# Gates batch by batch, bias additions over 128 rows, and context keys in rows of their own

### Which function is being tuned?

```python
# first feed-forward
h = relu(einsum('bsh,oh->bso', x, gate_w1) + gate_b1)
g = (einsum('bso,eo->bse', h, gate_w2) + gate_b2).mean(axis=1)
mW1 = W1 + einsum('be,efh->bfh', g, TW1)
mb1 = b1 + g @ Tb1
mW2 = W2 + einsum('be,ehf->bhf', g, TW2)
mb2 = b2 + g @ Tb2
out = einsum('bsf,bhf->bsh', gelu(einsum('bsh,bfh->bsf', x, mW1) + mb1[:, None, :]), mW2) + mb2[:, None, :]
# second attention, 16 heads of 16
k = concatenate([extra_k, k], axis=2); v = concatenate([extra_v, v], axis=2)
out = softmax(einsum('bhnd,bhmd->bhnm', q * scale, k)) @ v
```

### What was edited?

The hidden products of the gate run for one batch at a time, through three banks; VectorE instead of ScalarE copies the transposed rows, and ScalarE sums the hidden rows in the pass that computes them (`accum_out`). The `ones` and `bias2` of the bias products have 128 rows, those beyond the ninth of bias2 zero, in place of 9. Fillers of `keep_warm` move: six ahead of the gate and one for each of the first bias products go, and one stands ahead of each of the first two merges. Casts and differences of the keys go to other places in the chunks, at most one to a chunk and engine, and the second store of keys goes behind a chunk's loads. The context keys get rows of 384 columns (8 zeros ahead of them, stored with them), and the 112 own keys a buffer of their own, so that each product for the maximum is made in two, and the scores of the last part need no padding.

```diff
@@ -19,8 +19,9 @@
 KD = D // P
 BT = B * T
 CHUNK = 125
-SK = S2 + 1
-NKEY = SK + T
+FIRST = 8
+SK = FIRST + S2 + 1
+NKEY = SK - FIRST + T
 EPS = 1e-5
 
 
...
@@ -154,13 +153,12 @@
 def pad_keys(w, k_t):
 
     w.nc.gpsimd.memset(k_t[0:ROWS_MAX, :, 0:FIRST], 0.0)
-    return w.nc.gpsimd.memset(k_t[0:ROWS_MAX, :, KPAD - P + T:KPAD], 0.0)
 
 
 def load_keys(w, eng, b, k_t):
 
     for row, n in ((0, 2), (2, 3), (5, 1)):
-        eng.dma_start(k_t[row * DH:(row + n) * DH, :, FIRST:FIRST + SK],
+        eng.dma_start(k_t[row * DH:(row + n) * DH],
                       w.k_parts[b, 0:n].rearrange("q (d g) (r s) -> (q d) (g r) s", d=DH, r=2)).then_inc(w.k_in[b], 16)
 
 
@@ -174,6 +172,7 @@
     w.gate1, w.gate2, w.gate2_rep = (m.rearrange("p (k n) -> p k n", k=KD) for m in (gate1, gate2, gate2_rep))
     w.packed_biases = sb("packed_biases", [E + 1, D + 1])
     w.tb2, w.gate2_b = split_columns(w.packed_biases, D, 1)
+    w.ones, w.bias2 = sb("ones", [P, P]), ctx.enter_context(w.nc.sbuf_tensor("s2_bias2", [P, B, D], F32))
     w.gate_in = w.sem("gate_in")
     w.k_raw = [sb(f"k_raw{k}", [P, 2 * SK]) for k in range(2)]
     w.k_split = [ctx.enter_context(w.nc.sbuf_tensor(f"s2_k_split{k}", [P, PARTS, 2 * SK], BF16)) for k in range(2)]
...
@@ -299,6 +298,8 @@
                     if b < K_EARLY:
                         pad_keys(w, w.k_t[b])
                     nc.gpsimd.memset(w.v[b][0:T, NC - 1, :, DH:DH + 1], 1.0)
+                nc.gpsimd.memset(w.ones[:], 1.0)
+                nc.gpsimd.memset(w.bias2[:], 0.0)
 
             @block.vector
             def _(dve):
@@ -512,10 +513,11 @@
 
         return list(ON_DVE).index(c)
 
-    RESTS = {0: ((1, 1),), 3: ((2, 0),), 4: ((2, 1), (3, 0)), 5: ((3, 1),)}
-    CASTS = {1: ((2, 0),), 2: ((2, 1), (3, 0)), 3: ((3, 1),)}
+    RESTS = {0: ((0, 1),), 1: ((1, 0),), 2: ((1, 1),), 3: ((2, 0),), 4: ((2, 1),), 5: ((3, 0),), 6: ((3, 1),)}
+    CASTS = {0: ((1, 1),), 1: ((2, 0),), 2: ((2, 1),), 3: ((3, 0),), 4: ((3, 1),)}
     RING = 4
     H_BANK, Y_BANK = 4, 6
+    HID_BANKS = (0, 2, 3, 0, 2, 3, 0, 2)
     with ExitStack() as ctx:
         sb = lambda n, s, d=F32: ctx.enter_context(nc.sbuf_tensor("s2_" + n, s, d))
         sem = w.sem
...
@@ -566,6 +566,7 @@
                     if c == TW_RING:
                         load_attention(w, sp)
                     if c == TW_RING + 1:
+                        store_keys(w, sp, 1)
                         for n in range(B):
                             load_values(w, sp, n)
                 for b in range(K_EARLY):
@@ -579,19 +580,19 @@
             def _(dve):
                 chain = Chain(dve, S["chain"])
                 nc.vector.tensor_scalar(var[:], w.mean_var[:, :, 1], EPS, None, ALU.add).then_inc(S["var_done"], 1)
-                nc.vector.memset(ones[:], 1.0).then_inc(S["ones_done"], 1)
                 chain.link(nc.vector.memset(gate_1[:], 1.0))
                 dve.wait_ge(S["root_done"], 1)
                 dve.wait_ge(S["var_done"], 1)
                 chain.link(inverse_root(nc, chain, w.rstd[:, :, 0], root[:], var[:], tmp[:]))
-                for b in range(B):
-                    normalised(nc, w, xn[:, b, :], b).then_inc(S["xn_done"], 1)
+                for b in range(B + 1):
+                    if b < B:
+                        normalised(nc, w, xn[:, b, :], b).then_inc(S["xn_done"], 1)
+                    if b > 0:
+                        dve.wait_ge(S["x_tr"], b)
+                        nc.vector.tensor_copy(x_t[:, :, (b - 1) * T:b * T],
+                                              w.bank(3 + b, P, KD * T).rearrange("p (k t) -> p k t", k=KD))\
+                            .then_inc(S["x_t_done"], 1)
                 rest_keys(w, dve, 0, 0)
-                for o in range(KD):
-                    dve.wait_ge(S["hid_done"], o + 1)
-                    nc.vector.tensor_reduce(hid_sum[:, o, :], hid[:, o, :].rearrange("p (b t) -> p b t", b=B), AX.X,
-                                            ALU.add).then_inc(S["hid_sum_done"], 1)
-                rest_keys(w, dve, 0, 1)
                 dve.wait_ge(S["gate_done"], 1)
                 nc.vector.tensor_tensor(gate_sel[:], gate_er[:].unsqueeze(2).broadcast_to([P, B, ER]),
                                         w.same_row.unsqueeze(1).broadcast_to([P, B, ER]), ALU.mult).then_inc(S["sel_done"], 1)
@@ -600,10 +601,8 @@
                                         w.ident[0:E, 0:E].unsqueeze(1).broadcast_to([E, B, E]), ALU.mult)\
                     .then_inc(S["diag_done"], 1)
                 for b in range(B):
-                    last = nc.vector.tensor_scalar(bias2[:, b, :], w.tb2, gate_1[:, b:b + 1], None, ALU.mult)
+                    last = nc.vector.tensor_scalar(bias2[0:E + 1, b, :], w.tb2, gate_1[:, b:b + 1], None, ALU.mult)
                 last.then_inc(S["bias2_done"], 1)
-                rest_keys(w, dve, 1, 0)
-
                 dve.wait_ge(S["gate_rep"], 1)
                 chain.link(nc.vector.tensor_copy(gate[:].rearrange("p b e -> p (b e)"), w.bank(H_BANK + 1, P, B * E)))
                 chain.link(nc.vector.tensor_tensor(bias1_terms[:], w.tb1.unsqueeze(2).broadcast_to([P, FC, B, E]),
...
@@ -681,24 +680,21 @@
                 act.wait_ge(S["var_done"], 1)
                 nc.scalar.activation(root[:], var[:], ACT.Sqrt).then_inc(S["root_done"], 1)
                 act.wait_ge(w.gate_in, N_GATE)
+                cast_keys(w, act, 0, 0)
                 for b in range(B):
-                    act.wait_ge(S["x_tr"], b + 1)
-                    nc.scalar.activation(x_t[:, :, b * T:(b + 1) * T], w.bank(4 + b, P, KD * T).rearrange("p (k t) -> p k t", k=KD),
-                                         ACT.Copy).then_inc(S["x_t_done"], 1)
-                cast_keys(w, act, 0, 0)
-                for o in range(KD):
-                    act.wait_ge(S["hid_ps"], o + 1)
-                    nc.scalar.activation(hid[:, o, :], w.bank(2 + o, P, BT), ACT.Relu, bias=w.gate1_b[:, o:o + 1])\
-                        .then_inc(S["hid_done"], 1)
-                cast_keys(w, act, 0, 1)
+                    for o in range(KD):
+                        act.wait_ge(S["hid_ps"], KD * b + o + 1)
+                        nc.scalar.activation(hid[:, o, b * T:(b + 1) * T], w.bank(HID_BANKS[KD * b + o], P, T), ACT.Relu,
+                                             bias=w.gate1_b[:, o:o + 1], accum_out=hid_sum[:, o, b:b + 1])\
+                            .then_inc(S["hid_sum_done"], 1)
                 act.wait_ge(S["gate_ps"], 1)
                 nc.scalar.activation(gate_er[:], w.bank(H_BANK, P, B), ACT.Identity, bias=w.gate2_rep_b,
                                      scale=1.0 / T).then_inc(S["gate_done"], 1)
                 nc.scalar.activation(gate_1[0:E, :], w.bank(H_BANK)[0:E, B:2 * B], ACT.Identity, bias=w.gate2_b[0:E],
                                      scale=1.0 / T).then_inc(S["gate_done"], 1)
                 nc.scalar.activation(w.table[:, 3:4], w.ident[:, 0:1], ACT.Gelu_apprx_tanh)
+                cast_keys(w, act, 0, 1)
                 cast_keys(w, act, 1, 0)
-                cast_keys(w, act, 1, 1)
                 act.wait_ge(S["bias1_done"], 1)
                 for c in range(FC):
                     act.wait_ge(S["h_ps"], c + 1)
...
@@ -713,30 +709,36 @@
                         cast_keys(w, act, *key_part)
                     n = FC // K_EARLY
                     heads = slice(c % n * (H // n), (c % n + 1) * (H // n))
-                    nc.scalar.activation(w.k_t[c // n][ROWS:ROWS_MAX, heads, FIRST:FIRST + SK],
+                    nc.scalar.activation(w.k_t[c // n][ROWS:ROWS_MAX, heads, FIRST:SK],
                                          w.ident[ROWS:ROWS_MAX, ROWS:ROWS_MAX][:, heads].unsqueeze(2)
-                                         .broadcast_to([H, H // n, SK]), ACT.Copy)
+                                         .broadcast_to([H, H // n, SK - FIRST]), ACT.Copy)
                 nc.scalar.activation(w.table[:, 4:5], w.ident[:, 0:1], ACT.Sqrt)
 
             @block.tensor
             def _(pe):
                 w.keep_warm(8, 1)
+                def hidden(b):
+                    pe.wait_ge(S["x_t_done"], b + 1)
+                    for o in range(KD):
+                        pe.wait_ge(S["hid_sum_done"], max(KD * b + o - 2, 0))
+                        for kk in range(KD):
+                            last = nc.tensor.matmul(w.bank(HID_BANKS[KD * b + o], P, T), w.gate1[:, kk, o * P:(o + 1) * P],
+                                                    x_t[:, kk, b * T:(b + 1) * T], start=(kk == 0), stop=(kk == KD - 1))
+                        last.then_inc(S["hid_ps"], 1)
+
                 for b in range(B):
                     pe.wait_ge(S["xn_done"], b + 1)
                     for kk in range(KD):
                         last = nc.tensor.transpose(w.bank(4 + b)[:, kk * T:(kk + 1) * T], xn[:, b, kk * P:(kk + 1) * P],
                                                    w.ident[0:T, 0:T])
```

(70 more changed lines are left out.)

### Where does the old version spend its time?

The page is one execution under the profiler, slowest core; times in us unless marked ns, Lnnn a source line. Parts: engine busy times, 40 slices in busy tenths (PEclk is TensorE's granted clock), DMA queues, the critical chain, the costliest instruction groups (busy, mean ns, idle before and its releaser), DMA issues.

```text
span 268.2 us, 5253 instructions; the slowest of 8 cores (262.4 to 268.5 us)
## 1 busy us (share of the span) xinstructions
PE 241.8 (90%) x2092; PEld 180.7 (67%) x2092; DVE 183.4 (68%) x428; ACT 110.4 (41%) x219; POOL 18.7 (7%) x42
## 2 busy tenths in 40 slices
PE   7999999999999999989977689989799689889991
PEld 3474576999999899973443456557466468768870
DVE  4758469559888688817638786788767852483755
ACT  5390550034325303334251475767736473410400
POOL 2000000000000000002211000000000250150111
PEclk9999995599999999999999999999979999979997
DMA  6999999998999996101999900000000000000101
GB/s 149 295 339 338 335 340 329 237 320 265 291 324 348 220 191 166 61 0 12 187 324 122 158 5 2 4 1 2 2 2 0 2 2 0 2 0 1 34 0 34
DMA packets 18009, 36.51 MB, mean 136 GB/s; under 512 B 1937, under 2 KB 13698, under 8 KB 15554
## 3 DMA queue, kind: packets, MB, share of 16 engines
q1 hardware_dynamic: 17834, 36.06, 49.7%
q10 hardware_dynamic: 152, 0.13, 0.2%
HBM read 33.03 MB, written 2.77 MB: 133 GB/s over the span
## 4 chain that ended last, share of the span: by engine, by line
PE 33%; DVE 13%; issue 4%; ACT 1%; POOLq 0%; POOL 0%; DVEq 0%
PE banks L1630 5%; DVE s_neg_max L1204 5%; PE banks L1605 5%; PE banks L1519 4%; PE banks L128 4%; PE banks L1503 3%; PE banks L1422 3%; PE banks L1474 2%; PE banks L1453 2%; DVE s_q_t L1211 1%; DVE s_rest L1187 1%; PE banks L1544 1%; PE banks L1573 1%; DVE s_xn L83 1%; PE banks L1430 1%
## 5 line engine op out<-in xcount | busy, mean ns | idle before, releaser
L755 PEld LDWEIGHTS banks<-s_gate_sel,s_tw 128*128 128x128 f32 x416 | 51.1, 202 | 2.7 <-issue 2.3
L755 PE MATMUL banks<-s_gate_sel,s_tw 128*128 128x64 f32 x416 | 51.4, 284 | 0.0
L128 PE MATMUL banks<-zeros 128*128 128x512 bf16 x164 | 49.4, 413 | 2.1 <-DVE zeros L306 1.2
L1204 DVE TENSOR_REDUCE s_neg_max<-banks 112x3 bf16<-112x1464 f32 (+1 forms) x24 | 36.3, 1514 | 12.0 <-PE banks L1474 11.9
L1075 ACT ACTIVATE s_prob<-banks 128x448 f32<-128x448 f32 x64 | 33.5, 544 | 24.1 <-PE banks L1503 23.5
L626 DVE SCALAR_TENSOR_TENSOR s_m_dve<-s_tw,s_gate,s_m_dve 128x256 f32<-128x256 f32 x84 | 35.2, 478 | 9.5 <-issue 6.6
L708 ACT ACTIVATE s_act_t<-banks,s_bias 128x112 f32<-128x112 f32 x32 | 8.7, 355 | 58.4 <-PE banks L787 58.4
L128 PEld LDWEIGHTS banks<-zeros 128*128 128x128 bf16 x164 | 16.1, 104 | 21.5 <-issue 10.1
L1503 PEld LDWEIGHTS banks<-s_q_t,s_k_t 112*128 112x128 bf16 x256 | 17.1, 99 | 8.5 <-issue 3.1
L1503 PE MATMUL banks<-s_q_t,s_k_t 112*128 112x112 bf16 x256 | 22.4, 215 | 0.4 <-ACT s_prob L1075 0.4
L645 DVE TENSOR_TENSOR s_m<-banks,s_base 128x512 f32<-128x512 f32 x26 | 17.8, 685 | 2.4 <-PE banks L755 2.3
(11 more groups left out here) (239 smaller groups left out, 321.3 us busy)
## 6 DMA issues: line engine op xcount, KB each, us to landing
s_tw<-in_tw SPq DMA_DIRECT2D x16, 1024.0 KB, 12.3
k_parts<-s_k_split SPq DMA_DIRECT2D x4, 564.0 KB, 9.6
s_k_t<-k_parts SPq DMA_DIRECT2D x4, 564.0 KB, 13.9
s_base<-in_w_t SPq DMA_DIRECT2D x16, 128.0 KB, 13.3
s_v<-in_ctx_v SPq DMA_DIRECT2D x4, 408.0 KB, 8.8
s_k_raw<-in_ctx_k SPq DMA_DIRECT2D x4, 376.0 KB, 10.3
s_k_t<-k_parts SPq DMA_DIRECT2D x4, 376.0 KB, 12.7
s_weights<-in_weights SPq DMA_DIRECT2D x1, 1024.0 KB, 9.5
```

The lines of the kernel that those rows point to most:

```text
L128: self.nc.tensor.matmul(self.bank(bank), self.zeros16[:, 0:P], self.zeros16[:], start=True, stop=True)
L755: last = nc.tensor.matmul(w.bank(n % RING)[:, u * B * ER:(u + 1) * B * ER], tile(u), sel, start=True, stop=True)
L1204: nc.vector.tensor_reduce(neg_max[half][:, ROWS + first:ROWS + end, 0], w.banks[0:T, MAX:MAX + end - first, 0:NKEY], AX.X, ALU.max, negate ...
```

### How long did it take before?

| | us |
|---|---|
| median of 3 runs | 276.25 (270.73 to 302.25) |
| the profiled execution | 271.0 |
| its span, slowest core (core 4 of 0 to 7) | 268.5 |
| spans of its cores | 262.4 to 268.5 |
| TensorE busy, on the core of the page (span 268.2) | 241.8 (90%) |
| VectorE busy | 183.4 (68%) |
| ScalarE busy | 110.4 (41%) |

### What was predicted before the run?

The prediction took TensorE, with its clock, to bound stage 2 from 43 us on. It summed 271.0 - 3.9 - 0.9 + 0.7 = 266.9 us, rounded to 266.5, 8 times in 10 between 260.5 and 272.5 us.

### Did it help?

The edit cost 2.5% of the run time.

The changed kernel took 278.0 us (median of 5 runs, 275.4 to 279.6) beside 271.9 us of the kernel before (5 runs). The ratio is 1.0246, with a 95% interval from 1.0211 to 1.0281: slower by 2.5%. The profiled execution took 277.85 us.

The account below looks back on a forecast made before the run.

Parts of the forecast that it names:

- From 43 us on TensorE is the limit of stage 2.: Stage 2, profiled core: TensorE is busy all through 43 to 60 us, so half clock there is paid in full.
- The clock held up by the bias products of 128 rows and the fillers, -3.9 us: Stage 2, TensorE: clock stays up on all cores, so the slowest falls to core 0's span of 264.6 us: -3.9 us.
- The gate batch by batch, -0.9 us: Gate chain before merging: the sum rides on ScalarE and products begin earlier, but stream as many columns: -0.9 us.
- The score products in two, +0.7 us: Stage 3: cutting each score product adds issue and weight loads, estimated 0.03 us in 24 groups: +0.7 us.
- Larger key transfers bring nothing: Stage 3 key reads: they fall where the product at 138 us did not wait for keys, so no gain.
- The other side, as stated: Later clock drops vanish too, slowest core reaches 262.4 us, execution about 264 us; faster by over 2% had chance 0.42.

### Why was the prediction wrong?

The main cause of the measured 2.5% is the new schedule of the key work, through the transfers. Put alone into the kernel before, it made that slower by 2.7% (0.7 to 4.6%); with the old schedule put back into the changed kernel, the ratio to the kernel before went from 1.025 to 0.998. With the new schedule kept and only the four loads of context values moved behind the last chunk of weights, the ratio was 0.990 (0.983 to 0.996), so the loss runs mostly through the queue of transfers. The schedule moves the second difference of batch 0's keys into chunk 0, so the first store of keys is issued at 41.0 us in place of 34.0 (core 1), and it moves the second store and the load behind it from 40.8 to 62.1 us. The stores of core 1, before and then after:

```profile
33.98 0.39 SPq L215 DMA_DIRECT2D k_parts<-s_k_split  x1
...
40.82 0.38 SPq L215 DMA_DIRECT2D k_parts<-s_k_split  x1
```

```profile
40.98 0.39 SPq L214 DMA_DIRECT2D k_parts<-s_k_split  x1
...
62.12 0.43 SPq L214 DMA_DIRECT2D k_parts<-s_k_split  x1
```

Little else stands in the queue meanwhile (chunk 4's loads at 44.5 and 51.2 us), as chunk loads wait for free buffers. At 42 to 54 us the transfer engines are used to 0.65 to 0.78 on the eight cores, where they were at 0.93 to 1.01. That is some 3 us of transfer time lost (a quarter of 12 us), and the store and the load, some 1 MB, are still to be moved ahead of the last chunk. Which of the two moved stores does the harm was not tried separately. On core 1 the second matrix of chunk 7 let VectorE start at 97.8 us instead of 91.4; VectorE waited 8.7 us, TensorE 5.0 us behind it.

The second half of the cost is TensorE's clock. It was full when the gap of 5.0 us began, and then stood at half (0.50, so 1.2 of 2.4 GHz) up to 113 us. The row of products from 100.1 to 118.2 us took 18.1 us; the same row took 10.7 us before, from 97.1 to 107.7:

```profile
97.06 1.99 PE L787 MATMUL banks<-s_x_t,s_m 128*128 128x112 f32 x16
...
107.71 1.99 PE L787 MATMUL banks<-s_x_t,s_m 128*128 128x112 f32 x16
```

Gap and slow products make 5.0 + 7.4 = 12.4 us, which is nearly all that lies between this core's stage 2 of 109.2 us and the 96.6 us that it took when the context values were moved behind the last chunk. By the Trainium skill, page "TensorE: Matmul & The Clock Gate", section "HAM oscillation — how this bites in real kernels", waits for transfers between groups of products put the array back to the slow clock; this trace agrees, with the 5.0 us gap and the 0.50 behind it.

A smaller part of the cost does not run through the transfers. The schedule also puts a key difference of 0.95 us between two of VectorE's merges at about 50 us, and TensorE's gap ahead of 55 us is 2.11 us in the changed kernel on the cores whose clock was up till then (1, 2 and 4), where it is 1.24 us with the old schedule and the values moved. Two of these cores kept their clock; on core 4 it fell, the merge of 32 behind the gap took 6.96 us, and stage 2 took 101.5 us although the wait for chunk 7 left TensorE a gap of 0.31 us only.

Step by step:

- "From 43 us on TensorE is the limit of stage 2." This is the step that failed. It was read from a core at half clock, where slow products hide most of the wait for transfers. On cores 0, 3 and 6 before, whose clock had stayed up, VectorE already waited 4.3, 3.4 and 4.9 us for chunk 7, against 0 to 1.9 us on the other five. TensorE and the transfers were limits only a few us apart: whoever speeds up the first needs the second. In the changed kernel VectorE was busy for all of 42 to 54 us on core 1 and TensorE for 10.08 of these 12 us, and at 90 to 100 us the stage waited for a load. With the old key schedule put back, and the early drop mostly gone, the kernel took 0.998 of the time before (273.2 us), and only with 1.6 MB of values moved out of the way as well did it come to 267.0 us (0.966 of the runs beside it, 0.982 of the 271.9 us of before).
- The new schedule of the key work was given no price at all, and it cost 2.7% when it was put alone into the kernel before. The prediction looked at the reads of stage 3 and asked whether anybody waits for them; it did not ask what fills the queue at 42 to 54 us once the stores leave it.
- The clock held up by the bias products of 128 rows and the fillers, -3.9 us: the mechanism held, though the clock did not stay up whole. The granted clock at 33 to 54 us was 0.67 to 0.76 on five cores before; after, it was 0.92 on five and 1.00 on three. In the changed kernel with the old key schedule and the values moved, stage 2 of the slowest core took 96.3 us where the kernel before with its values moved took 100.9. That is 4.6 us, with the gate's part in it, which is at most 0.1 us by the cores at full clock (96.0 against 96.1 us). Which of the two parts holds the clock was not separated.
- The gate batch by batch, -0.9 us: from the start of stage 2 to the selected gates it went from 9.36 to 8.52 us. But 9.00 us was measured with the new gate and the old places of the key work, so the gate itself gave 0.36 us, and the other 0.48 us came from casts and differences moved out of its way. With the old gate, moving them gave nothing (9.37 us). The gain did not reach the end. With transfers relieved, stage 2 took 96.6 us with the new schedule and 96.0 us on most cores with the old one, beside 96.1 us on the cores of the kernel before whose clock stayed up.
- The score products in two, +0.7 us: no cost can be seen. The second part runs 0.21 us beside the end of the first, the pair ends after 0.41 us as the whole did, and stages 3 and 4 took 143.2 us against 143.3 in the median of the cores.
- Larger key transfers bring nothing: right for the time of stage 3. They do change the queue: the six reads of keys were issued within 3.3 us instead of 14.0 (core 1).
- The other side, as stated, was a still better clock. The way that came true, a slower kernel by transfers that come late, had a chance of 0.08 and no sentence. The 0.4 us between the sum of 266.9 us and the stated 266.5 us has no step either; it decides nothing.

The late landing has a second part. In the changed kernel with the reads of the stored keys held back until chunk 7 was there, VectorE's wait fell from 6.3 to 3.1 us in the median, and the kernel took 0.997 (0.984 to 1.009) of the time before. The Trainium skill, page "DMA: Bandwidth & Descriptors", section "Queues, rings and completion order", says that each engine consumes the descriptors of a ring in order, while a later one may finish before an earlier one. In-order use alone would leave a load untouched by what is queued behind it; measured was 13.7 in place of 16.9 us from issue to use (medians of the eight cores, one execution each, in different sessions), and the measurement decides. Whether it is that overlap, or memory shared with other cores' reads, was not tried. The kernel before has these reads behind chunk 7 too, and VectorE's waits with the reads in large pieces and the old schedule (3.2 to 5.6 us) were like those of its full-clock cores, so the reads add to the level of the wait and are not what the change brought.

### What carries over to other kernels?

Where transfers are at 95 to 100% of their engines' time over most of a stage, a hole in the queue puts off every load behind it, unless bytes ahead of that load are taken away: before a store or load is moved, ask what takes its place, and which later load then has how many bytes ahead of it. Read the limit of a stage on the cores that run at full clock; a core at half clock shows the kernel with its waits for transfers mostly hidden. And look for the consumer that starts early: a merge planned two chunks ahead needs its load two chunks ahead, and everything in that engine's order waits with it.

### What did the runs show of the hardware?

- A gap of 5.0 us on TensorE was followed by 13 us at half clock although the engine was busy for 12.88 of them; the slow products cost more (7.4 us) than the gap. The length of the gap does not settle it alone: in the changed kernel TensorE's gap ahead of the same group of 16 products was 0.98 us on core 2 and 1.99 us on core 0, and the group took 2.04 us on both (and on core 4, behind 0.31 us); on core 7 it was 1.87 us, and on cores 5, 3, 6 and 1 it was 3.25 to 5.02 us, and there the group took 3.75 or 3.76 us.
- Stage 2 takes the same time on all cores to 0.03 us (96.57 to 96.60 us with the values moved) as long as no clock falls after 55 us and VectorE's wait for the last load is short: with waits of 2.6 to 3.3 us it took 96.57 to 96.59 us on five cores. The spread of 97.8 to 109.2 us in the changed kernel is longer waits and the clock.
- Two products in place of one, on 32 rows each with three side by side, end as early as the one did (0.41 us), since the 0.21 us of the second overlaps the first.
- Reads issued behind a load on the same queue went with a later landing: 16.9 us from issue to use with them, 13.7 us with the reads held back, in the median of eight cores of one execution each.
